# Spreading eight experts' combination weights over the partitions by transfers through memory

## The diff under test

The selectors and `m_bcast` are gone. `combT` is plain float32 on 8 partitions, without the split into three parts. SyncE writes it to an internal buffer in memory and, after that has landed, reads each expert's row back to all 128 partitions, into eight buffers `wide` of their own. `m_scale` reads `wide` in place of the PSUM bank. The matmul that adds the biases is in float32. On VectorE the first scale of a turn stands behind the statistics of the next sequence. To make room, `row` shares its space with `prod`.

```diff
@@ sync @@
+            def spread(c):
+                sp.wait_ge(s_combT, c + 1)
+                sp.dma_start(weights[c], combT[0:E, :]).then_inc(s_weights, 16)
+                sp.wait_ge(s_weights, 16 * (c + 1))
+                for e in range(E):
+                    if positive(c):
+                        sp.wait_ge(s_scaled, (c - 1) * E + e + 1)
+                    sp.dma_start(wide[e][:, :], weights[c, e:e + 1, :].broadcast_to([P, T])).then_inc(s_wide[e], 16)
+
+            spread(0)
+            spread(1)
+            for c in range(2, B):
+                spread(c)
+                store(c - 2)
+            store(B - 2)
+            store(B - 1)
@@ tensor: a_comb, m_bcast @@
-                pe.wait_ge(s_comb3, c + 1)
+                pe.wait_ge(s_comb, c + 1)
                 pe.wait_ge(s_oh_s, c + 1)
-                for t in range(NT):
-                    last = nc.tensor.transpose(A0[0:3 * E, t * P:(t + 1) * P].bitcast(FR), comb3[:, t, :], ident_r[:, :])
-                last.then_inc(s_combT_ps, 1)
+                transpose_tiles(lambda t: A0[0:E, t * P:(t + 1) * P], lambda t: comb[:, t, :], E, P).then_inc(s_combT_ps, 1)
-            def m_bcast(c, k):
-                if positive(c * E + k - 1):
-                    pe.wait_ge(s_scaled, c * E + k - 1)
-                if k == 1:
-                    pe.wait_ge(s_combT, c + 1)
-                mm(CB[:, :], sel_s[:, (k - 1) * C:k * C], combT[:, :]).then_inc(s_cbc, 1)
@@ scalar: a_combT @@
-                identity(combT[0:3 * E, :], A0[0:3 * E, :]).then_inc(s_combT, 1)
+                    act.wait_ge(s_weights, 16 * c)
+                identity(combT[0:E, :], A0[0:E, :]).then_inc(s_combT, 1)
@@ vector: m_scale, iteration @@
-                dve.wait_ge(s_cbc, c * E + k)
+                dve.wait_ge(s_wide[k - 1], 16 * (c + 1))
...
-                v.tensor_tensor(act_c[k % NC][:, :], act_s[k][:, :], CB[:, :], ALU.mult).then_inc(s_scaled, 1)
+                v.tensor_tensor(act_c[k % NC][:, :], act_s[k][:, :], wide[k - 1][:, :], ALU.mult).then_inc(s_scaled, 1)
@@
-                m_scale(i, 1)
                 a_stats(i + 1)
                 a_aggr(i + 1)
+                m_scale(i, 1)
@@ gpsimd: a_comb @@
                 g.tensor_tensor(comb[:, :, :], ohw[:, :, 0, :], ohw[:, :, 1, :], ALU.add).then_inc(s_comb, 1)
-                g.tensor_copy(comb3[:, :, 0:E], comb[:, :, :])
-                g.tensor_copy(comb3[:, :, 2 * E:3 * E], comb[:, :, :]).then_inc(s_combh, 1)
-                g.tensor_tensor(comb3[:, :, E:2 * E], comb[:, :, :], comb3[:, :, 0:E].bitcast(F32), ALU.subtract).then_inc(s_comb3, 1)
```

More of the change, by code:

```diff
@@ L43, with build_program @@
 NROW = R_PROJ + NT * C
-def build_program(nc, x, consts, sels, w_pr, w_up, w_dn, w_pj, b_dn, vecs, rows, w_qkv, w_ex, w_p1, w_r1, w_r2, out):
+def build_program(nc, x, consts, w_pr, w_up, w_dn, w_pj, b_dn, vecs, rows, w_qkv, w_ex, w_p1, w_r1, w_r2, out):
     with ExitStack() as ctx:
@@ L55, in build_program @@
         cst = sb("cst", [P, NCONST])
-        sel = sb("sel", [2 * E, E * C])
         vec = sb("vec", [P, NVEC])
-        row = sb("row", [2, NROW])
         row_r = sb("row_r", [2, NROW], FR)
         row_s = sb("row_s", [P, NROW], FR)
-        bdn = sb("bdn", [3 * E, C])
-        bdn_r = sb("bdn_r", [3 * E, C], FR)
-        bdn_s = sb("bdn_s", [P, C], FR)
+        bdn = sb("bdn", [E, C])
+        bdn_s = sb("bdn_s", [P, C])
         ones_s = sb("ones_s", [P, P], FR)
-        sel_s = sb("sel_s", [P, E * C], FR)
         wpr, wpr_h, wpr_l = sb("wpr", [P, PR]), sb("wpr_h", [P, PR], FR), sb("wpr_l", [P, PR], FR)
@@ L73, in build_program @@
         wsum, wsum_r, wsum_s = sb("wsum", [V3, C]), sb("wsum_r", [V3, C], FR), sb("wsum_s", [P, C], FR)
-        ident_r = sb("ident_r", [P, P], FR)
         wp1 = sb("wp1", [P, C])
@@ L98, in build_program @@
         comb = sb("comb", [P, NT, E])
-        comb3 = sb("comb3", [P, NT, 3 * E], FR)
-        combT = sb("combT", [P, T], FR)
+        combT = sb("combT", [P, T])
+        wide = [sb(f"wide{e}", [P, T]) for e in range(E)]
         act_s = [sb(f"act_s{i}", [P, T]) for i in range(EX)]
@@ L122, in build_program @@
         mask = sb("mask", [P, NT, E])
-        prod = [sb(f"prod{i}", [P, 2, NT, C]) for i in range(2)]
+        prods = sb("prods", [P, 2, 2, NT, C])
+        prod = [prods[:, i] for i in range(2)]
+        row = prods[0:2].rearrange("p i h e d -> p (i h e d)")[:, 0:NROW]
         sum4 = [sb(f"sum4{i}", [P, NT, C]) for i in range(2)]
@@ L131, in build_program @@
         UP = ps[0:2]
-        CB, Y = ps[2], ps[3]
+        Y = ps[3]
         A0, A1 = ps[4:6]
         L0, L1 = ps[6:8]
+        weights = nc.dram_tensor("weights", (B, E, T), F32, kind="Internal").ap()
         ident = cst[:, C_ID:C_ID + P]
@@ L192, in build_program @@
         s_comb = sem("s_comb")
-        s_combh = sem("s_combh")
-        s_comb3 = sem("s_comb3")
         s_combT_ps = sem("s_combT_ps")
@@ L198, in build_program @@
         s_silu = sem("s_silu")
-        s_cbc = sem("s_cbc")
+        s_weights = sem("s_weights")
+        s_wide = [sem(f"s_wide{e}") for e in range(E)]
         s_scaled = sem("s_scaled")
@@ L273, in _ @@
                 sp.dma_start(dst[:, :], src).then_inc(s_proj_in, 16)
-            for dst, src in ((wup, w_up), (sel, sels)):
-                sp.dma_start(dst[:, :], src).then_inc(s_up_in, 16)
+            sp.dma_start(wup[:, :], w_up).then_inc(s_up_in, 16)
             for dst, src in ((wdn, w_dn), (bdn, b_dn)):
@@ L278, in _ @@
             sp.dma_start(xs[:, 1:B].rearrange("p b t d -> p (b t) d"), x_dram(x, 1, B - 1)).then_inc(s_x_in, 16)
-            for dst, src in ((row, rows), (wqkv, w_qkv), (wex, w_ex), (wp1, w_p1), (wr1, w_r1), (wr2, w_r2)):
-                sp.dma_start(dst[:, :], src).then_inc(s_late_in, 16)
+            for dst, src in ((row, rows), (wqkv[:, :], w_qkv), (wex[:, :], w_ex), (wp1[:, :], w_p1), (wr1[:, :], w_r1), (wr2[:, :], w_r2)):
+                sp.dma_start(dst, src).then_inc(s_late_in, 16)
             def store(c):
@@ L284, in store @@
                 sp.dma_start(x_dram(out, c), xs[:, c]).then_inc(s_out_done, 16)
-            for c in range(B):
-                store(c)
+            def spread(c):
[13 more added lines that the diff above has]
+            store(B - 1)
             sp.wait_ge(s_out_done, 16 * B)
@@ L515, in head @@
                 m_up(0, 5)
-                m_bcast(0, 1)
                 m_up(0, 6)
                 m_up(0, 7)
-                m_bcast(0, 2)
                 m_up(0, 8)
                 a_xT(1)
-                m_bcast(0, 3)
                 m_down(0, 0)
-                m_bcast(0, 4)
                 m_down(0, 1)
                 a_prj(1)
-                m_bcast(0, 5)
                 m_down(0, 2)
-                m_bcast(0, 6)
                 m_down(0, 3)
                 a_kvg(1)
-                m_bcast(0, 7)
                 m_down(0, 4)
                 a_wei(1)
-                m_bcast(0, 8)
                 m_down(0, 5)
@@ L549, in iteration @@
                 m_up(i, 1)
-                m_bcast(i, 1)
                 m_up(i, 2)
@@ L553, in iteration @@
                 l_qkv(i - 1, 0)
-                m_bcast(i, 2)
                 m_up(i, 3)
@@ L559, in iteration @@
                 m_up(i, 6)
-                m_bcast(i, 3)
                 a_xT(i + 1)
@@ L565, in iteration @@
                 l_qkv(i - 1, 1)
-                m_bcast(i, 4)
                 m_down(i, 1)
@@ L569, in iteration @@
                 l_expert(i - 1, 0)
-                m_bcast(i, 5)
                 a_prj(i + 1)
@@ L573, in iteration @@
                 l_qkv(i - 1, 3)
-                m_bcast(i, 6)
                 m_down(i, 3)
                 a_kvg(i + 1)
-                m_bcast(i, 7)
                 l_expert(i - 1, 1)
                 m_down(i, 4)
-                m_bcast(i, 8)
                 a_wei(i + 1)
@@ L606, in tail @@
                 m_up(B - 1, 1)
-                m_bcast(B - 1, 1)
                 m_up(B - 1, 2)
@@ L611, in tail @@
                 m_up(B - 1, 3)
-                m_bcast(B - 1, 2)
                 m_up(B - 1, 4)
                 l_logits(B - 2)
-                m_bcast(B - 1, 3)
                 m_up(B - 1, 5)
@@ L619, in tail @@
                 l_qkv(B - 2, 1)
-                m_bcast(B - 1, 4)
                 m_down(B - 1, 1)
                 m_up(B - 1, 7)
-                m_bcast(B - 1, 5)
                 m_up(B - 1, 8)
@@ L626, in tail @@
                 m_down(B - 1, 2)
-                m_bcast(B - 1, 6)
                 l_expert(B - 2, 0)
@@ L630, in tail @@
                 m_down(B - 1, 3)
-                m_bcast(B - 1, 7)
                 m_down(B - 1, 4)
                 l_expert(B - 2, 1)
-                m_bcast(B - 1, 8)
                 m_down(B - 1, 5)
@@ L717, in a_combT @@
                 act.wait_ge(s_combT_ps, c + 1)
-                if positive(c * EX):
+                if positive(c):
                     act.wait_ge(s_down, c * EX)
```

(34 more changed lines are left out.)

## The computation

```python
xn = layernorm(x)                                   # x: 8 x 512 x 128, float32
scores = softmax(xn @ gate_w.T)                     # 8 experts
topk_w, topk_i = top_k(scores, 2)
comb = (one_hot(topk_i, 8) * (topk_w / topk_w.sum())[..., None]).sum(1)
h = silu(einsum('nd,edh->neh', xn, up_w) + up_b)
y = einsum('neh,ehd->ned', h, down_w) + down_b
x = x + attention0(xn) * silu((y * comb[..., None]).sum(1) + shared(xn))
# then the second layer: softmax linear attention, and one expert per position
```

## The kernel as it stood

| | before |
|---|---|
| time, median of 3 runs | 386.11 us (383.83 to 387.98) |
| profiled execution: time | 385.32 us |
| its span | 383.5 us |
| granted TensorE clock, mean | 0.939 |
| TensorE matmul busy | 325.3 us (85%) |
| VectorE busy | 292.9 us (76%) |
| GpSimd busy | 236.4 us (62%) |
| ScalarE busy | 197.6 us (52%) |
| chain that ended last: TensorE / GpSimd / VectorE / ScalarE | 43% / 24% / 12% / 2% |
| moved by transfers | 7.06 MB |

### Its profile

The page is one execution under the profiler, slowest core; times in us unless marked ns, Lnnn a source line. Parts: engine busy times, 40 slices in busy tenths (PEclk is TensorE's granted clock), DMA queues, the critical chain, the costliest instruction groups (busy, mean ns, idle before and its releaser), DMA issues.

```text
span 383.5 us, 5741 instructions
## 1 busy us (share of the span) xinstructions
PE 325.3 (85%) x1658; PEld 257.6 (67%) x1658; DVE 292.9 (76%) x810; ACT 197.6 (52%) x347; POOL 236.4 (62%) x287
## 2 busy tenths in 40 slices
PE   1879659998799969998899969998799969995962
PEld 0547437877678847876688857877688858873641
DVE  2766957699678987699578977699678974896682
ACT  3786426942576426842586426942586327811402
POOL 6257423498448865598348865598448855693192
PEclk9999768999899999999699989999899989998996
DMA  7800000000000001000100000000000001000000
GB/s 230 251 1 0 2 2 0 3 0 2 27 1 2 1 0 30 1 2 0 28 2 1 2 1 27 2 1 3 27 1 2 1 0 29 0 0 3 0 27 27
DMA packets 7284, 7.06 MB, mean 18 GB/s; under 512 B 812, under 2 KB 5828, under 8 KB 7254
## 3 DMA queue, kind: packets, MB, share of 16 engines
q1 hardware_dynamic: 7254, 6.70, 5.9%
HBM read 4.60 MB, written 2.10 MB: 17 GB/s over the span
## 4 chain that ended last, share of the span: by engine, by line
PE 43%; POOL 24%; DVE 12%; issue 8%; ACT 2%; POOLq 1%; DVEq 0%; ACTq 0%
PE bank L295 39%; POOL sum L1494 8%; DVE xn L968 6%; POOL sum L1499 5%; POOL act_l L1486 4%; PE bank L305 4%; POOL sel L1504 2%; POOL rs L1439 2%; DVE prod L1198 1%; ACT act_h L679 1%; DVE st L955 1%; DVE qk L1129 1%; DVE qk_sum L1120 1%; POOL ohw L1465 0%; POOL ve L1435 0%
## 5 line engine op out<-in xcount | busy, mean ns | idle before, releaser
L1486 POOL TENSOR_TENSOR act_l<-act_c,act_h 128x512 fp32r<-128x512 f32 x64 | 83.8, 1320 | 51.8 <-ACT act_h L679 51.2
L1066 DVE TENSOR_TENSOR act_c<-act_s,bank 128x512 f32<-128x512 f32 x64 | 43.7, 683 | 26.7 <-ACT act_s L732 9.5
L732 ACT ACTIVATE act_s<-bank,vec 128x512 f32<-128x512 f32 x72 | 49.5, 687 | 24.9 <-PE bank L295 24.6
L1494 POOL TENSOR_TENSOR sum<-prod 128x512 f32<-128x512 f32 x32 | 43.3, 1353 | 16.8 <-DVE prod L1198 16.8
L679 ACT ACTIVATE act_h<-act_c 128x512 fp32r<-128x512 f32 x64 | 39.2, 623 | 18.3 <-PE bank L295 14.6
L968 DVE TENSOR_SCALAR xn<-xs,mv,rs 128x128 f32<-128x128 f32 x64 | 43.8, 743 | 5.0 <-POOL rs L1439 5.0
L295 PE MATMUL bank<-row_s,ones_s 128*128 128x512 f32 (+1 forms) x104 | 42.0, 404 | 5.8 <-ACT attT L679 4.8
L1198 DVE TENSOR_TENSOR prod<-bank,mask 128x512 f32<-128x512 f32 x64 | 42.6, 674 | 0.0
L295 PE MATMUL bank<-xh,wup_h 128*128 128x512 f32 x72 | 34.8, 483 | 0.0
L295 PE MATMUL bank<-act_h,wdn_h 128*128 128x512 f32 x72 | 30.0, 417 | 3.3 <-POOL act_l L1486 3.3
L295 PE MATMUL bank<-xl,wup_h 128*128 128x512 f32 x72 | 32.3, 449 | 0.0
(11 more groups left out here) (166 smaller groups left out, 810.5 us busy)
## 6 DMA issues: line engine op xcount, KB each, us to landing
out<-xs SPq DMA_DIRECT2D x8, 256.0 KB, 2.3
wup<-w_up SPq DMA_DIRECT2D x1, 576.0 KB, 3.9
wdn<-w_dn SPq DMA_DIRECT2D x1, 576.0 KB
wex<-w_ex SPq DMA_DIRECT2D x1, 512.0 KB
cst<-consts SPq DMA_DIRECT2D x1, 281.5 KB, 3.0
xs<-x SPq DMA_DIRECT2D x1, 256.0 KB, 2.6
wqkv<-w_qkv SPq DMA_DIRECT2D x1, 192.0 KB
wpj<-w_pj SPq DMA_DIRECT2D x1, 64.0 KB, 3.6
```

The lines of the kernel that those rows point to most:

```text
L732: nc.scalar.activation(act_s[k][:, :], UP[k % 2][:, :], ACT.Silu, bias=vec[:, V_UP + e:V_UP + e + 1]).then_inc(s_silu, 1)
L1066: v.tensor_tensor(act_c[k % NC][:, :], act_s[k][:, :], CB[:, :], ALU.mult).then_inc(s_scaled, 1)
L1486: g.tensor_tensor(act_l[k % NR][:, :], src[:, :], act_h[k % NR][:, :].bitcast(F32), ALU.subtract).then_inc(s_act_l, 1)
L1494: g.tensor_tensor(sum4[b][:, :, :], prod[b][:, 0], prod[b][:, 1], ALU.add).then_inc(s_sum4, 1)
```

## A guess before measuring

It took a turn of 43.3 us as a chain of waits through TensorE (24.7 us), then GpSimd and VectorE. 386 us + 2 us for the turns + 2 us for the first sequence = 390 us, range 377 to 402.

## On the chip

The edit cost 2.6% of the run time.

The changed kernel takes 395.54 us, median of 4 runs (393.97 to 395.82), against 385.43 us before: ratio 1.0259, 95% interval 1.0209 to 1.0309. It is slower by 10.1 us.

A forecast was written before the change was run, and what follows sets the result against it.

The forecast's parts named there:

- TensorE gets back 1.4 to 1.9 us a turn: TensorE, each turn: eight spreads gone save about 2.1 us, less what the float32 bias matmul costs; net 1.4 to 1.9 us.
- The float32 bias matmul takes back 0.2 to 0.7 us of TensorE: TensorE, each turn: adding the biases in float32 takes 0.2 to 0.7 us more, against the saving from the spreads.
- the three small GpSimd operations that go buy little: GpSimd, each turn: 1.1 us of operations go, but the sum behind them waited for VectorE's product anyway.
- The scales collide with the low parts and eat the gain: VectorE and GpSimd, each turn: scales with both operands in SBUF slow both engines; net 0 to 0.7 us more.
- The transfers are in time within a turn: Reads ahead of a turn's scales: no wait expected, weights being ready at 181.0 us and the first scale at 188.3 us.
- The first sequence, whose transfers nothing hides, costs 2 us: First sequence only, where the scale closely followed the weights: the transfers add 2 us to the whole.
- The way to the other side, 376 us if nothing collides: Strongest opposing case: scales fall between low parts, TensorE's 1.4 us over seven turns arrive in full, 376 us.

## Looking back

### Why the prediction was right in direction and too small

The main cause of the measured 10 us is where the scale's second operand lies. Read from SBUF, it makes VectorE's scale and GpSimd's low part exclude each other. With the same transfers and the same waits, but the operand in a PSUM bank, the kernel took 378.6 us in place of 395.5 us, 16.9 us less. With the first sequence's wait for the transfers gone in both, it took 377.2 us in place of 390.5 us, 13.3 us less. (Between the profiled executions it is 11.3 us; the one with the PSUM operand took 384.06 us, at a lower mean clock than the four shortest, 0.919 against 0.941.) The second cause is the first trip through memory, which nothing hides: without that wait the kernel took 390.5 us in place of 395.5 us, 5.0 us less. With the operand in PSUM the same wait is worth 1.4 us by medians and 6.3 us between profiled executions, so its size is less certain. Both causes together cost 18.3 us (395.5 - 377.2). Against them stands a relief of 8.0 us: with both removed the kernel took 377.2 us, and that before 385.2 us in the same comparison. -8.0 + 18.3 = +10.3 us.

How the collision looks in the changed kernel is seen in two stretches of its timeline, VectorE and then GpSimd:

```profile
206.86 1.39 DVE L1037 TENSOR_TENSOR act_c<-act_s,wide 128x512 f32<-128x512 f32 x1
208.17 0.68 DVE L1169 TENSOR_TENSOR prods<-bank,mask 128x512 f32<-128x512 f32 x1
...
212.23 1.59 DVE L1037 TENSOR_TENSOR act_c<-act_s,wide 128x512 f32<-128x512 f32 x1
...
206.40 3.00 POOL L1451 TENSOR_TENSOR act_l<-act_c,act_h 128x512 fp32r<-128x512 f32 x2 [1.79 <-ACT act_h L657]
210.27 4.70 POOL L1451 TENSOR_TENSOR act_l<-act_c,act_h 128x512 fp32r<-128x512 f32 x3 [0.88 <-ACT act_h L657]
```

The scale comes at 206.86 us, in the middle of the first of two low parts. It lasts 1.39 us, 0.7 us longer than an undisturbed one, which is about what the low part still needed (206.40 + 1.29 = 207.69 us). The second low part then waits for the scale: two low parts take 3.00 us, where two take 2.55 us in the kernel with the PSUM operand, and three take 4.70 us against 3.79 us there. The product `prods`, one of whose inputs is in PSUM, runs beside a low part at 208.17 us and takes its usual 0.68 us. The Trainium skill, page "SBUF — State Buffer", section "SBUF: two separate sides", states it as an exclusive lock on a shared pair of ports: of a VectorE operation with two SBUF inputs and a GpSimd operation that reads SBUF, whichever starts first holds the pair for its whole instruction. This trace agrees, in both directions.

Point by point. The span is cut at an operation that every turn has, GpSimd's reciprocal root for the second layer's layernorm: the first stage ends with the first of them, then come six turns, the next-to-last stage and, behind the eighth of them, the last stage. Stage lengths are those of one profiled execution of each kernel.

- **TensorE gets back 1.4 to 1.9 us a turn: a little less.** The kernel before without its spreads had turns of 41.43 us in place of 42.78 us, 1.35 us less (375.65 us in all, against 385.55 us).
- **The float32 bias matmul takes back 0.2 to 0.7 us of TensorE, and the three small GpSimd operations that go buy little: together they move no turn.** TensorE's busy time for the bias grew by 0.75 us a turn, from 3.1 to 9.1 us in eight. Turns were 41.45 us with both in effect (the changed kernel without its two costs) and 41.43 us without (the kernel before without the spreads); as these kernels also differ in the transfers and in the place of the first scale, only the sum is shown to be nothing.
- **The scales collide with the low parts and eat the gain, 0 to 0.7 us a turn more, about 2 us in all: right.** Turns grew by 0.28 us on the mean, and those and the next-to-last stage together by 2.1 us. Moving the operand alone from SBUF to PSUM gives back 1.63 us a turn, a little more than the relief's 1.35 us. The pieces were set too high: 0.4 us for each of six low parts, 2.4 us a turn, where the mean low part grew by 0.18 us, 1.4 us in eight; and up to 0.4 us for a scale, where the mean one grew by 0.24 us. That the net came out so close is in part luck.
- **The transfers are in time within a turn: right.** One scale of 64 idled for a transfer.
- **The first sequence, whose transfers nothing hides, costs 2 us: this term failed, by its size.** The first stage took 57.14 us in place of 52.04 us, 5.1 us more. The step took a write, a wait for its landing and a read for less than the runs show (the first scale ran 4.2 us later, at 29.54 in place of 25.32 us, and the write alone took 1.46 us), and did not count that the eight scales of that stage collide too. Without the wait that stage was 5.9 us shorter, with the operand alone in PSUM 1.3 us shorter (55.86 us), with both 7.6 us shorter (49.53 us), which is 2.5 us less than before the change.
- **The last stage: missing in the sum, and so put at nothing.** It was 2.4 us longer (40.6 against 38.2 us), though the change touches nothing in it. In the five kernels without extra matmuls in the place of the spreads it took 40.3 to 41.2 us, in the three with them 38.2 to 38.5 us. The granted clock of the 8 us that begin 5 us into this stage is 0.79 of full speed before and 0.52 in the changed kernel (close to the level of 1.2 GHz), and 0.81 when 64 filler matmuls that nobody reads are put into the changed kernel in the places of the spreads. So the matmuls in these places keep the stage short, though before the change the last of them starts 14.6 us ahead of the pause of 2.7 us from which TensorE comes back at the lower clock; that the clock carries it is read from these rows. This rests on one profiled execution of each of eight kernels, all of which agree. What in the number or place of these matmuls decides it wasn't tried.
- **The way to the other side, 376 us if nothing collides,** was named as the strongest. With neither the collision nor the first wait the kernel took 377.2 us. That arithmetic held; but both costs had to vanish for it, and neither did.

The predicted 390 us was 5.5 us short: 3.1 us from the first sequence and 2.4 us from the last stage.

### What to carry to other kernels

Before you move an elementwise operand from PSUM to SBUF, look at what GpSimd does at that moment: the scale with both inputs in SBUF ran no faster here (minimum 673 against 669 ns) and, where it met GpSimd's subtraction, the two waited in turn, which cost 13 to 17 us over 64 scales. Count a trip through memory once for every place where nothing hides it, first of all the first turn, as write, landing, read. And when matmuls go, compare stage by stage, in stages without them too: in the kernel before without its spreads the last stage, at the lower clock for longer, took back 2.4 of the 11.0 us that the other stages had gained (span of 374.9 in place of 383.5 us).

### What the runs showed of the hardware

- TensorE's clock in the last stage: after 2.7 us of idling (behind `xn`), it stayed at the lower level until about 368 us in the changed kernel, some 10 us; in 8 us of them TensorE was busy for 7.13 us. The kernel before, with the same matmuls in that stage, was at full clock again from about 354 us, some 4 us after its restart. The Trainium skill, page "TensorE: Matmul & The Clock Gate", section "What's actually happening", says that "the default state is throttled, and activity releases the throttle"; the rows agree in direction, and show that the same sequence of matmuls can take some 4 us to the release in one program and some 10 us in another, in one profiled execution of each.
- One operand's place, with no other change, cost 18.6 us on 385.2 us: the kernel before took 403.76 us with its scales reading SBUF, with a median scale of 983 ns where the minimum was 673 ns.
- The transfers moved 23.9 MB in place of 7.1 MB, and with the operand in PSUM and all of them running the turns were as short (41.43 us) as in a kernel without them (41.43 us): 2 MB a turn cost the engines nothing that a turn shows.

The rows of the first point, one matmul of the kernel before, then three of the changed kernel, the first of them the same one:

```profile
354.41 0.39 PE L295 MATMUL bank<-xl,wr_h 128*64 128x512 f32 x1
...
361.39 0.63 PE L307 MATMUL bank<-xl,wr_h 128*64 128x512 f32 x1
...
367.57 0.52 PE L307 MATMUL bank<-wqkv_h,xl 128*128 128x384 f32 x1
...
368.54 0.34 PE L307 MATMUL bank<-wqkv_h,xl 128*128 128x384 f32 x1
```
